# A thirty-pass recurrence regrouped: one operation for 256 columns, the turn behind a joint product, four passes to a loop body

**Profile.** The page is one execution under the profiler, slowest core; times in us unless marked ns, Lnnn a source line. Parts: engine busy times, 40 slices in busy tenths (PEclk is TensorE's granted clock), DMA queues, the critical chain, the costliest instruction groups (busy, mean ns, idle before and its releaser), DMA issues.

```text
span 512.1 us, 10040 instructions
## 1 busy us (share of the span) xinstructions
PE 463.0 (90%) x3071; PEld 290.6 (57%) x3071; DVE 335.9 (66%) x890; ACT 340.5 (66%) x892; POOL 154.7 (30%) x160
## 2 busy tenths in 40 slices
PE   2999988888898889887899999999999988799996
PEld 1543325453352442532898999999999954455323
DVE  2656744372462652734699999999999948956664
ACT  1235663557548556575799999999999965026662
POOL 4710300300000000000477777777777722002000
PEclk9999999998999999999799999999999999988999
DMA  6329200000000000000000000000000000000651
GB/s 258 81 77 283 67 1 0 1 0 19 16 13 5 16 18 16 0 0 0 1 1 0 0 0 0 0 0 0 0 0 0 0 0 2 3 1 0 140 112 42
DMA packets 11826, 15.02 MB, mean 29 GB/s; under 512 B 3136, under 2 KB 10624, under 8 KB 11552
## 3 DMA queue, kind: packets, MB, share of 16 engines
q1 hardware_dynamic: 11152, 13.43, 9.4%
q10 hardware_dynamic: 144, 1.22, 0.6%
q0 software_dynamic: 512, 0.13, 0.3%
HBM read 14.12 MB, written 0.66 MB: 29 GB/s over the span
## 4 chain that ended last, share of the span: by engine, by line
issue 45%; PE 25%; POOL 21%; DVE 4%; ACT 3%; DMA 1%; POOLq 1%; ACTq 0%
PE ps L580 25%; POOL f_rstd_sb L562 18%; POOL ids L544 1%; DVE act_h L1276 1%; POOL wide L554 1%; ACT squares L1084 1%; DMA idx<-token_idx 1%; ACT logs L1089 1%; DVE space L1282 1%; DVE space L1276 1%; POOLq L561 1%; POOLq L559 0%; DMA ids<-id_table,idx 0%; DVE norm_tmp L1282 0%; ACT rstd L1093 0%
## 5 line engine op out<-in xcount | busy, mean ns | idle before, releaser
L562 POOL TENSOR_TENSOR f_rstd_sb<-f_sumsq,minus_half 128x4 f32<-128x4 f32 x120 | 120.8, 1007 | 199.5 <-DVE f_sumsq L1539 199.5
L580 PE MATMUL ps<-ct,space 128*128 128x128 f32 x496 | 92.6, 311 | 1.5 <-ACT space L1192 1.3
L1282 DVE SCALAR_TENSOR_TENSOR space<-ps,f_c_gain,space 128x128 f32<-128x128 f32 x240 | 73.1, 346 | 15.1 <-ACT space L1182 8.4
L580 PEld LDWEIGHTS ps<-ct,space 128*128 128x128 f32 x496 | 69.6, 191 | 13.8 <-ACT space L1192 7.2
L580 PE MATMUL ps<-f_w,space 128*128 128x128 f32 x480 | 74.4, 278 | 0.0
L1192 ACT ACTIVATE space<-space 128x128 f32<-128x128 f32 x240 | 67.8, 309 | 1.8 <-DVE space L1282 0.4
L580 PEld LDWEIGHTS ps<-f_w,space 128*128 128x128 f32 x480 | 64.3, 195 | 0.0
L1187 ACT ACTIVATE f_squares<-ps 128x128 f32<-128x128 f32 x240 | 62.5, 277 | 2.0 <-PE ps L580 1.6
L1182 ACT ACTIVATE space<-ps,f_c 128x256 f32<-128x256 f32 x120 | 55.3, 461 | 1.5 <-PE ps L580 1.2
L837 PE MATMUL ps<-ct,space 128*128 128x128 f32 x240 | 52.2, 300 | 1.2 <-DVE space L1276 1.2
L1539 DVE TENSOR_REDUCE f_sumsq<-f_squares 128x4 f32<-128x260 f32 x120 | 49.6, 414 | 2.0 <-ACT f_squares L1187 2.0
(11 more groups left out here) (248 smaller groups left out, 688.3 us busy)
## 6 DMA issues: line engine op xcount, KB each, us to landing
wide<-share_dram SPq DMA_DIRECT2D x12, 256.0 KB, 6.6
wide<-id_dram SPq DMA_DIRECT2D x3, 768.0 KB, 7.5
space<-id_dram SPq DMA_DIRECT2D x3, 768.0 KB, 7.0
ct<-consts ACTq DMA_DIRECT2D x1, 1192.0 KB, 6.0
wt<-weights SPq DMA_DIRECT2D x1, 1150.0 KB, 8.5
la<-layer_a SPq DMA_DIRECT2D x4, 225.5 KB, 2.6
lb<-layer_b SPq DMA_DIRECT2D x4, 194.5 KB, 2.4
space<-id_dram SPq DMA_DIRECT2D x3, 256.0 KB, 4.3
```

Of the source, the lines that this page charges most:

```text
L562: nc.gpsimd.tensor_tensor(f_rstd_sb[:, g, :], f_sumsq[:, g, :], minus_half[:, :], ALU.pow).then_inc(f_rstd, 1)
L580: return nc.tensor.matmul(o, l, r, start=start, stop=stop, **kw)
L1282: return V.scalar_tensor_tensor(out=o, in0=a, scalar=s, in1=b, op0=op0, op1=op1)
```

**Starting point.**

- median of three runs: 514.24 us (509.29 to 515.03)
- the profiled execution: 514.24 us, span 512.1 us, granted clock 0.979
- TensorE busy: 463.0 us (90%)
- VectorE busy: 335.9 us (66%)
- ScalarE busy: 340.5 us (66%)
- GpSimd busy: 154.7 us (30%)

**Reference program.**

```python
def _L0_ffn_ref(x, ln_w, ln_b, W, b):
    C = 64
    EPS = 1e-05
    N_ITERS = 30

    def _layernorm(x, w, bias):
        mu = jnp.mean(x, axis=-1, keepdims=True)
        var = jnp.mean(jnp.square(x - mu), axis=-1, keepdims=True)
        return (x - mu) * jax.lax.rsqrt(var + EPS) * w + bias

    def step(h, _):
        h = h + 0.01 * jnp.tanh(h)
        h = h * jax.nn.sigmoid(h)
        h = _layernorm(h, ln_w, ln_b)
        h = jnp.einsum('bsc,dc->bsd', h, W) + b
        return (h, None)
    x, _ = jax.lax.scan(step, x, None, length=N_ITERS)
    return x
```

**Change tried.** A group's Silu, Square and the sum before Silu become one operation on 256 columns each. The centring matrix and the centred weights stand side by side in one tile of 256 columns, and one product for each half group gives both results, into one bank for each group; two products make a group, and both are counted as one. The turn of an earlier group now stands behind both products. Square waits for the second product. The loop body holds four passes (16 slots), two passes stand ahead of it, and the loop runs seven times.

```diff
+AHEAD = 2
+BODY = 4
...
+        f_cw = sb("f_cw", [P, 2 * P])
...
-        def centred(k):
-
-            return ps[:, k, 0:P]
+        def products(g):
+
+            return ps[:, (2, 3, 6, 7)[g], :].rearrange("p (k m w) -> p k m w", k=2, m=2)
+
+        def centred(g):
+
+            return products(g)[:, :, 0, :].rearrange("p k (h d) -> p k h d", h=HALVES)
 
         def mapped(g):
-            return ps[:, (2, 3, 6, 7)[g], 0:GC]
+
+            return products(g)[:, :, 1, :].rearrange("p k (h d) -> p k h d", h=HALVES)
...
+            for s in range(AHEAD * NG):
+                power(s, s % NG)
+            with pool.Fori(0, (ITERS - AHEAD) // BODY) as i:
+                for r in range(BODY * NG):
+                    power(i * (BODY * NG) + (AHEAD * NG + r), r % NG)
...
+            def product(s, t, k):
+                pe.wait_ge(f_gate_ready, s + 1)
+                return mm(products(t)[:, k, :, :].rearrange("p m w -> p (m w)"), half_group(f_gate, t, k), f_cw[:, :])
+
             def slot(s, t, ending=False):
                 if not ending:
-
-                    for k in range(2):
-                        pe.wait_ge(f_gate_ready, s * 2 + k + 1)
-                        mm(centred(k), half_group(f_gate, t, k), C("center")).then_inc(f_centred, 1)
+                    product(s, t, 0)
+                    product(s, t, 1).then_inc(f_mapped, 1)
                 if runs(s, 2, ending, t):
...
                         last = nc.tensor.transpose(state_ps(g)[:, k * P:(k + 1) * P], half_group(f_tok, g, k), C("ident"))
                     last.then_inc(f_turned, 1)
-                if not ending:
-                    for k in range(2):
-                        last = mm(mapped(t)[:, k * P:(k + 1) * P], half_group(f_gate, t, k), f_w[:, :])
-                    last.then_inc(f_mapped, 1)
...
                     g = (t - 1) % NG
-                    for k in range(2):
-                        act.wait_ge(f_centred, s * 2 + k - 1)
-                        A_(f_squares[:, 4 * g + 2 * k:4 * g + 2 * k + 2, 0:D], centred(k).rearrange("p (h d) -> p h d", h=HALVES),
-                           ACT.Square).then_inc(f_squared, 1)
+                    act.wait_ge(f_mapped, s)
+                    A_(f_squares[:, 4 * g:4 * g + 4, 0:D].rearrange("p (k h) d -> p k h d", k=2), centred(g),
+                       ACT.Square).then_inc(f_squared, 1)
                 if not ending:
-                    for k in range(2):
-                        act.wait_ge(f_mid_ready, s * 2 + k + 1)
-                        A_(half_group(f_gate, t, k), half_group(f_mid, t, k), ACT.Silu, scale=1.0 / NORM_GAIN).then_inc(f_gate_ready, 1)
+                    act.wait_ge(f_mid_ready, s + 1)
+                    A_(group(f_gate, t), group(f_mid, t), ACT.Silu, scale=1.0 / NORM_GAIN).then_inc(f_gate_ready, 1)
...
-                    for k in range(2):
-                        STT(half_group(f_mid, t, k), state_ps(t)[:, k * P:(k + 1) * P], f_c_gain[:, 0:1], half_group(f_tanh, t, k),
-                            ALU.add, ALU.add).then_inc(f_mid_ready, 1)
+                    STT(group(f_mid, t), state_ps(t), f_c_gain[:, 0:1], group(f_tanh, t), ALU.add, ALU.add).then_inc(f_mid_ready, 1)
                 if runs(s, 1, ending, t):
                     g = (t - 1) % NG
-                    dve.wait_ge(f_squared, s * 2)
+                    dve.wait_ge(f_squared, s)
                     V.tensor_reduce(f_sumsq[:, g, :], f_squares[:, 4 * g:4 * g + 4, :], AX.X, ALU.add).then_inc(f_summed, 1)
```

More of the change, by code:

```diff
@@ L213, in build @@
         f_wt = sb("f_wt", [P, P])
-        f_w = sb("f_w", [P, P])
+        f_cw = sb("f_cw", [P, 2 * P])
         f_sumsq = sb("f_sumsq", [P, NG, 4])
@@ L339, in build @@
         f_rstd = sem("f_rstd")
-        f_centred = sem("f_centred")
         f_mapped = sem("f_mapped")
@@ L557, in _, with power @@
             pool.wait_ge(pool_order, 2)
[L559 to L562, removed]
+            def power(s, g):
+                pool.wait_ge(f_summed, s + 1)
+                nc.gpsimd.tensor_tensor(f_rstd_sb[:, g, :], f_sumsq[:, g, :], minus_half[:, :], ALU.pow).then_inc(f_rstd, 1)
+            for s in range(AHEAD * NG):
[3 more added lines that the diff above has]
+                    power(i * (BODY * NG) + (AHEAD * NG + r), r % NG)
             nc.gpsimd.memset(euler[:, :], math.e).then_inc(euler_set, 1)
@@ L838, in slot @@
                     last.then_inc(f_turned, 1)
-                if not ending:
-                    for k in range(2):
-                        last = mm(mapped(t)[:, k * P:(k + 1) * P], half_group(f_gate, t, k), f_w[:, :])
-                    last.then_inc(f_mapped, 1)
[L844 to L848, removed]
+            for s in range(AHEAD * NG):
+                slot(s, s % NG)
+            with pe.Fori(0, (ITERS - AHEAD) // BODY) as i:
+                for r in range(BODY * NG):
+                    slot(i * (BODY * NG) + (AHEAD * NG + r), r % NG)
             for t in range(2):
@@ L1184, in slot @@
                     g = (t - 1) % NG
-                    for k in range(2):
-                        act.wait_ge(f_centred, s * 2 + k - 1)
-                        A_(f_squares[:, 4 * g + 2 * k:4 * g + 2 * k + 2, 0:D], centred(k).rearrange("p (h d) -> p h d", h=HALVES),
-                           ACT.Square).then_inc(f_squared, 1)
+                    act.wait_ge(f_mapped, s)
+                    A_(f_squares[:, 4 * g:4 * g + 4, 0:D].rearrange("p (k h) d -> p k h d", k=2), centred(g),
+                       ACT.Square).then_inc(f_squared, 1)
                 if not ending:
-                    for k in range(2):
-                        act.wait_ge(f_mid_ready, s * 2 + k + 1)
-                        A_(half_group(f_gate, t, k), half_group(f_mid, t, k), ACT.Silu, scale=1.0 / NORM_GAIN).then_inc(f_gate_ready, 1)
[L1194 to L1198, removed]
+                    act.wait_ge(f_mid_ready, s + 1)
+                    A_(group(f_gate, t), group(f_mid, t), ACT.Silu, scale=1.0 / NORM_GAIN).then_inc(f_gate_ready, 1)
+            for s in range(AHEAD * NG):
+                slot(s, s % NG)
+            with act.Fori(0, (ITERS - AHEAD) // BODY) as i:
+                for r in range(BODY * NG):
+                    slot(i * (BODY * NG) + (AHEAD * NG + r), r % NG)
             slot(ITERS * NG, 0, True)
@@ L1406, in _ @@
             dve.wait_ge(late_weights_in, 16)
-            order.did(TS(f_w[:, :], bank(4)[:, 0:P], NORM_GAIN * D ** 0.5, None, ALU.mult, ALU.bypass))
+            order.did(V.tensor_copy(f_cw[:, 0:P], C("center")))
+            order.did(TS(f_cw[:, P:2 * P], bank(4)[:, 0:P], NORM_GAIN * D ** 0.5, None, ALU.mult, ALU.bypass))
             order.did(TT(f_c[:, :], bank(4)[:, P:P + 1], W("ffn_b"), ALU.add))
@@ L1544, in slot @@
                     TT(group(f_tok, g).rearrange("p (j h d) -> p j h d", j=2, h=HALVES),
-                       mapped(g).rearrange("p (j h d) -> p j h d", j=2, h=HALVES),
+                       mapped(g),
                        f_rstd_sb[:, g, :].rearrange("p (j h) -> p j h", j=2).unsqueeze(3).broadcast_to([P, 2, HALVES, D]), ALU.mult).then_inc(f_scaled, 1)
[L1548 to L1552, removed]
+            for s in range(AHEAD * NG):
+                slot(s, s % NG)
+            with dve.Fori(0, (ITERS - AHEAD) // BODY) as i:
+                for r in range(BODY * NG):
+                    slot(i * (BODY * NG) + (AHEAD * NG + r), r % NG)
             for t in range(2):
```

**Forecast.** A ring through one slot (Silu, joint products, Square, each whole and in series) of about 1.90 us was to bound the recurrence; 0.52 us more over 120 slots adds 62 us to 514.24, giving 576 us, 80% between 565 and 588.

**Outcome.** Slower: a run takes 12.7% more time than it did.

The changed kernel takes 577.38 us (573.66 to 581.52) against 511.91 us (509.29 to 515.03) for the kernel before: a ratio of 1.1274, 95% interval 1.1217 to 1.1331. It is slower by about 65 us.

The account below looks back on a forecast made before the run.

Parts of the forecast that it names:

- That ScalarE was the limit before: In the recurrence before the change, ScalarE's Silu, Tanh and Square run without a gap, 1.35 us a slot.
- That ScalarE would get lighter: Five Activates a slot become three (Silu about 0.42 us, Square 0.39), so ScalarE's own work falls to about 1.15 us.
- The 486 us on the other side: Cheap joint products keep the ring below ScalarE's 1.15 us; slots shrink by 0.24 us; faster by over 1%: 0.03.
- The size of the ring: Silu 0.42, joint products 1.04, Square 0.39, hand-overs 0.1, less 0.05 overlap: about 1.90 us a slot.
- That VectorE and GpSimd have room: In each slot of the changed recurrence, these two engines have room beside the ring of about 1.90 us.
- That fewer loop turns give back at most 3 us: Fewer turns of the recurrence's loop save at most 3 us, if the turn is on the ring at all.
- A group's own chain over four slots: Rival in the follow-up runs: the group's dependency chain sets the time; 577 us or more with Square later; no chance given.
- the widths or counts of the operations by themselves: Rival in the follow-up runs: these set the slot; Silu by halves 577 to 590 us, turn moved 577; no chance given.

**Why the prediction was right.**

**The main cause.** The change lengthened a ring that goes once through every slot: Silu, the products that Square waits for, Square, and the next Silu behind it in ScalarE's fixed order. Each of these now waits for the whole of the one before, and the mapped results are now made together with the ones that Square needs. The ring is 1.91 us a slot (Silu 0.41, hand-over 0.05, joint products 1.13, hand-over 0.04, and 0.28 from Square's start to the next Silu's), where the kernel before ran a slot in 1.39 us on average, and 119 slots at 0.52 us more are 62 of the 62.9 us by which the profiled span grew. That the parts of one slot add up to the slot proves little by itself. What shows the cause is that with one member altered the hand-overs stay at 0.04 to 0.05 us, so that nothing else is waited for, that the slot moves by what this member changed, and that the time comes out near the one forecast for it. With only the centring products left between Silu and Square, the slot was 1.49 us, and the kernel took 526.3 us against 577.4 (forecast 516). With Silu alone by halves it was 1.80 us, and the kernel took 564.5 us (forecast 565). With the turn of the earlier group moved in between the joint products, and filler products (whose results nobody reads) to keep the clock up, it was 2.14 us, and the kernel took 603.2 us (forecast 608).

The joint products are the larger part. From the kernel before with the longer loop body (510.7 us) to the one with whole groups but separate products (526.3 us) it is 15.6 us; from there to the changed kernel another 51.1.

**That ScalarE was the limit before** does not follow from its row without a gap. From 280 to 320 us ScalarE's records were busy for 39.58 of 40 us, but TensorE's for 39.94. The records of the kernel before show the same ring, by halves:

```profile
330.99 0.31 ACT L1192 ACTIVATE space<-space 128x128 f32<-128x128 f32 x1
...
331.35 0.75 PE L580 MATMUL ps<-ct,space 128*128 128x128 f32 x4
...
331.95 0.35 DVE L1282 SCALAR_TENSOR_TENSOR space<-ps,f_c_gain,space 128x128 f32<-128x128 f32 x1
...
332.14 0.28 ACT L1187 ACTIVATE f_squares<-ps 128x128 f32<-128x128 f32 x1
332.34 0.31 ACT L1192 ACTIVATE space<-space 128x128 f32<-128x128 f32 x1
```

The first half of Silu ends at 331.30, the two centring products run from 331.35 to 332.10, the second half of Square starts at 332.14, and the next Silu at 332.34: 0.31 + 0.05 + 0.75 + 0.04 + 0.20 = 1.35 us, the slot. The first half of the sum before Silu, which this Silu also needs, ended 0.04 us before it, at 332.30, so a second ring, through Tanh and that sum, was about as long. ScalarE's own five operations, with the overlap of 0.10 us that its back-to-back records show after the change, would take 0.31 x 2 + 0.46 + 0.28 x 2 - 5 x 0.10 = 1.14 us, an estimate. The forecast did not suffer, because it started from the measured slot.

**That ScalarE would get lighter:** right. After the change Silu takes 408 ns and Square 383 ns (estimated 0.42 and 0.39), and without its idle 0.85 us ScalarE's part of a slot is 1.06 us (estimated 1.15). The saved time became a wait: ScalarE stood idle ahead of Square for 103 us of the stage, until the joint products ended. The 486 us on the other side, a slot as short as ScalarE's own work, were out of reach: after the change, from Tanh's start to the start of the sum before Silu it is 0.50 us, the sum takes 0.48, and from Silu's start to the next Tanh's it is 0.31. With a hand-over of 0.03 these close a ring of about 1.32 us, which gives an estimate of 577 - 119 x 0.59 = 507 us at best.

In its section on the most-contended engine, the Trainium skill's page Perfetto Trace Analysis advises optimizing the engine with the highest occupancy first. ScalarE was close to full in this stage (39.58 of 40 us), its busy time there fell, and the kernel became slower; what a busy share doesn't show is the order in which two engines wait for each other.

**The size of the ring,** 1.90 us forecast and 1.908 measured: right as a sum, with two terms off in opposite directions. The joint products took 1.13 us, not 1.04. That term was scaled from 0.61 us for four records which follow other products without a wait; behind a wait for Silu, four such records took 0.71 us when the products stood apart, the same 0.10 us more. From Square's start to the next Silu's start it was 0.28 us, not 0.34, since the second operation starts 0.10 us before the first one's end, where 0.05 was assumed. The Trainium skill's page ScalarE: Activation LUTs, in What ACT_TABLE_LOAD costs, says that back-to-back Activates overlap by about 93 ns; this trace agrees with its 0.10 us. That the total of 576 us lies so close to 577.4 us is thus partly luck.

**That VectorE and GpSimd have room:** right for this kernel, but by little. With Square moved behind Silu, the idle time ahead of Square was gone, and the time stayed at 575.9 us: Square, the reduction, the scaling, the sum before Silu, and Silu then closed another ring of 1.90 us through VectorE's order. Cutting the first ring alone gave nothing.

**That fewer loop turns give back at most 3 us:** the body of four passes alone, put into the kernel before, took 510.65 us against 513.66 us, 3.0 us less. In the changed kernel all slots but the first take 1.91 us, those at a loop turn too, so the loop turn is not on its ring.

**What the prediction left out** is TensorE's clock. With the turn between the joint products the granted clock stood at 0.50 for the whole stage, and the kernel took 740.7 us; with filler products added it stood at 1.00, and it took 603.2 us. These two ran on different chips; the kernel before ran at a mean granted clock of 0.987 to 0.993 beside the first and 0.976 to 0.995 beside the second, so the chip alone is an unlikely cause, but no run excludes it. The profiled execution of the changed kernel kept 1.00 from 245 us to the stage's end, so the forecast held. At the half clock its slot would be the 2.85 us that the slots without a turn showed, an estimate of 577 + 119 x 0.94 = 689 us, outside the range.

**The strongest other theories** fell. A group's own chain over four slots was not the limit: after the change the sum is ready 0.62 us before the Silu that needs it, and the turn of its group ends 0.41 us before the Tanh that reads it. Neither were the widths or counts of the operations by themselves: with Silu in two halves, one instruction more in each slot, the kernel was 13 us faster, and with the same operations in another order, and filler outside the ring, 26 us slower.

**To carry to other kernels.**

Before you merge operations, follow the waits from one engine to another and back along each engine's fixed order: a ring that closes in one slot is a lower bound on the slot, whatever the engines' busy shares are. Halves with their own counts keep such a ring short (Silu by halves gave 13 us back), since a merged operation pays its whole length there; and a result that the next engine needs at once should not wait for one that is needed later (taking the joint products apart gave 51 us back). An engine without a gap is not yet the limit: look at whether its operations start just behind another engine's results. When a ring is cut by a new order, look for the next ring before you expect a gain.

**What the runs showed of the hardware.**

TensorE's granted clock stayed at its lower level (0.50, 1.2 GHz of 2.4) through a whole stage with work in every slot: with the turn between the joint products it was 0.50 over 200 us in which TensorE's records were busy for 152.63 us. TensorE had been idle for 1.82 and then 1.53 us ahead of the products at which the records became slow. The changed kernel has the same two idle times there and kept 1.00 in its profiled execution; with the products apart it was 0.50 from 245 to 250 us, 0.86 in the next 5 us, and 1.00 from 260 to 400 us. With the turn between and four small products added in each slot, 0.60 us of records, it was 1.00 from 300 to 450 us. The Trainium skill's page TensorE: Matmul & The Clock Gate, in What's actually happening, knows two levels, half rate and full rate, and these windows agree: long ones are at 0.50 or 1.00. What decides which level a loop with short gaps settles at, these runs don't show.
